# Private buffers for the last tile's rows, and an earlier place for three score chunks

**Profile.** The page is one execution under the profiler, slowest core; times in us unless marked ns, Lnnn a source line. Parts: engine busy times, 40 slices in busy tenths (PEclk is TensorE's granted clock), DMA queues, the critical chain, the costliest instruction groups (busy, mean ns, idle before and its releaser), DMA issues. The chain is left out here.

```text
span 1018.7 us, 15572 instructions
## 1 busy us (share of the span) xinstructions
PE 970.3 (95%) x5296; PEld 568.3 (56%) x5296; DVE 729.2 (72%) x1049; ACT 587.7 (58%) x993; POOL 427.9 (42%) x189
## 2 busy tenths in 40 slices
PE   2999999999999989999999999999799999999995
PEld 1444444444444435766667666666476666666662
DVE  6999999999999984455555555565534666766666
ACT  3888888888888842545555555565414323233332
POOL 8999999999999831000000000010100233323231
PEclk9999999999999999999999999999899999999998
DMA  4577767768867447769988889995386798888886
GB/s 162 178 227 255 246 217 257 249 215 262 254 214 230 138 130 262 228 190 258 301 292 295 292 288 301 348 287 175 134 335 208 231 322 294 304 287 295 296 294 213
DMA packets 130514, 253.72 MB, mean 249 GB/s; under 512 B 10577, under 2 KB 77009, under 8 KB 130449
## 3 DMA queue, kind: packets, MB, share of 16 engines
q1 hardware_dynamic: 129680, 250.77, 74.5%
q0 software_dynamic: 768, 2.10, 0.8%
HBM read 164.48 MB, written 83.89 MB: 244 GB/s over the span
## 5 line engine op out<-in xcount | busy, mean ns | idle before, releaser
L1189 PE MATMUL bank<-work 128*128 128x256 f32 (+1 forms) x992 | 237.0, 382 | 0.6 <-PEq L754 0.3
L1232 PE MATMUL bank<-work 128*128 128x512 f32 (+1 forms) x504 | 228.4, 596 | 2.6 <-DVE work L1325 2.6
L990 PE MATMUL bank<-work,ident 128*128 128x512 f32 x384 | 188.6, 614 | 20.4 <-DVE work L877 19.1
L1189 PEld LDWEIGHTS bank<-work 128*128 128x128 f32 x992 | 181.3, 190 | 35.4 <-issue 16.2
L1232 PEld LDWEIGHTS bank<-work 128*128 128x128 f32 x504 | 96.2, 191 | 97.8 <-issue 94.7
L1547 POOL TENSOR_TENSOR work<-work 128x1024 f32<-128x1024 f32 x30 | 70.7, 2357 | 186.4 <-DVE work L1378 186.4
L327 POOL DMA_INDIRECT work<-x_natural_scratch,gidx x16 | 14.8, 928 | 301.8 <-DVE gidx L301 298.2
L1300 DVE TENSOR_TENSOR work<-bank,sbias 128x256 f32<-128x256 f32 x64 | 27.1, 424 | 143.8 <-PE bank L1189 138.4
L990 PEld LDWEIGHTS bank<-work,ident 128*128 128x128 f32 x384 | 65.9, 191 | 105.8 <-issue 78.2
L990 PE MATMUL bank<-work 128*128 128x511 f32 x256 | 120.4, 593 | 0.0
L869 DVE SCALAR_TENSOR_TENSOR work<-work,decay 128x512 f32<-128x512 f32 x128 | 98.8, 830 | 0.0
(11 more groups left out here) (167 smaller groups left out, 1376.7 us busy)
## 6 DMA issues: line engine op xcount, KB each, us to landing
x_natural_scratch<-work SPq DMA_DIRECT2D x64, 512.0 KB, 5.1
work<-x_natural_scratch SPq DMA_DIRECT2D x64, 512.0 KB, 5.1
work<-in_kT SPq DMA_DIRECT2D x32, 512.0 KB, 3.8
work<-in_xT SPq DMA_DIRECT2D x32, 512.0 KB, 3.9
x0T_scratch<-work SPq DMA_DIRECT2D x32, 512.0 KB, 3.3
work<-x0T_scratch SPq DMA_DIRECT2D x32, 512.0 KB, 6.2
x1T_scratch<-work SPq DMA_DIRECT2D x32, 512.0 KB, 3.1
work<-x1T_scratch SPq DMA_DIRECT2D x32, 512.0 KB, 6.0
```

The source lines that it names most:

```text
L990: return nc.tensor.matmul(ps[:, at:at + n], w, v, start=start, stop=not start, skip_group_check=True)
L1189: last = nc.tensor.matmul(ps_s[p], xTb[p][:, c, :], Amat[:, i, :, c * 32:c * 32 + 32], start=(c == 0), stop=(c == NC - 1))
L1232: last = nc.tensor.matmul(ps_o[:, cols], attT[:, k * P:(k + 1) * P], Bmat[k][:, i, cols], start=(k == 0), stop=(k == 1), skip_group_check= ...
```

**Old kernel.**

| what | value |
| --- | --- |
| median of 3 runs | 1020.41 us (1019.72 to 1021.09) |
| the profiled execution: its time / its span | 1020.55 us / 1018.7 us |
| TensorE matmul busy | 970.3 us, 95% |
| VectorE busy | 729.2 us, 72% |
| ScalarE busy | 587.7 us, 58% |
| GpSimd busy | 427.9 us, 42% |
| mean DMA rate | 249 GB/s |
| first scores in the first tail's block / in the second's | 430.84 us / 780.93 us |
| TensorE waits before the transposes (L1201) for VectorE's L1337 | 2.6 us in 3 waits, longest 1.2 us |
| TensorE waits before the projection (L1232) for VectorE's L1325 | 2.6 us in 2 waits, longest 1.9 us |

**Reference program.**

```python
for _ in range(2):
    logits = rms(x, norm_pre_w) @ compete_w.T + compete_b
    vals, idx = top_k(swapaxes(logits, 1, 2), 4)
    written = einsum('bsk,bskd->bsd', softmax(vals), take(x @ write_w.T + write_b, idx))
    ws = rms(ws + written, norm_post_w)
    q = (x @ wq.T + bq).reshape(B, L, H, 64)
    kk, vv = ws @ wk.T + bk, ws @ wv.T + bv          # per head, 16 slots
    att = softmax(einsum('blhd,bshd->bhls', q, kk) * scale)
    ctx = einsum('bhls,bshd->blhd', att, vv).reshape(B, L, D)
    x = rms(x + ctx @ out_proj_w.T + out_proj_b, norm_post_w)
out = x_input + x
```

**Patch.** The last tile's residual rows and input rows get buffers of their own, `xr_last` and `xo_last`. Their loads are issued in the second tail behind the step for tile 7 and behind that for tile 15; the loads for tile 31 into the shared buffers are dropped. In the first iteration of both tails, seven score chunks of tile 1 instead of four stand ahead of the transposes of tile 0, and one instead of four behind them. All other iterations keep four and four.

```diff
+        xr_last, xo_last = cut(8192, C), cut(9216, C)
...
+                        if not first and b == 0:
+                            sp.dma_start(xr_last, xn_tiles[t][NT - 1, :, :]).then_inc(rows_last, 16)
+                        if not first and b == 1:
+                            sp.dma_start(xo_last, x[NT - 1, :, :]).then_inc(rows_last, 16)
...
                         for m in range(NT - 4, NT):
                             store(m, m % 2)
-                            if m + 2 < NT:
+                            if m + 2 < NT - 1:
                                 load_residual(m + 2, m % 2)
...
-                        for c in range(4 * part, 4 * part + 4):
+                        for c in range(at, to):
...
                     def body(m, p):
+
+                        before = 7 if isinstance(m, int) and m == 0 else 4
                         if exists(m + 1):
-                            scores(m + 1, 1 - p, 0)
+                            scores(m + 1, 1 - p, 0, before)
...
                         if exists(m + 1):
-                            scores(m + 1, 1 - p, 1)
+                            scores(m + 1, 1 - p, before, NC)
...
                     def last_rows(z):
 
-                        wait(dve, xr_in[1], NT * 16)
+                        dve.wait_ge(rows_last, 32)
...
-                            nc.vector.tensor_tensor(y[:, half], ps_o[:, half], xr[1][:, half], ALU.add)\
+                            nc.vector.tensor_tensor(y[:, half], ps_o[:, half], xr_last[:, half], ALU.add)\
...
-                        wait(dve, xo_in[1], NT // 2 * 16)
...
-                            nc.vector.scalar_tensor_tensor(z[:, half], z[:, half], stat[:, 2:3], xo[1][:, half],
+                            nc.vector.scalar_tensor_tensor(z[:, half], z[:, half], stat[:, 2:3], xo_last[:, half],
```

More of the change, by code:

```diff
@@ L1072, in tail @@
             else:
-                fin = tsem("final")
+                fin, rows_last = tsem("final"), tsem("last_rows_in")
                 last_o, last_y, last_z, last_sq, last_eps, last_fin = (
@@ L1182, in _, with scores @@
                 def _(pe):
-                    def scores(m, p, part):
+                    def scores(m, p, at, to):
                         i = m // NC
-                        if part == 0:
+                        if at == 0:
                             wait(pe, xT_in[p], (m // 2 + 1 + 16 * t) * 16)
                             wait(pe, bias_ok, m - 1)
-                        for c in range(4 * part, 4 * part + 4):
+                        for c in range(at, to):
                             last = nc.tensor.matmul(ps_s[p], xTb[p][:, c, :], Amat[:, i, :, c * 32:c * 32 + 32],
                                                     start=(c == 0), stop=(c == NC - 1))
-                        if part == 1:
+                        if to == NC:
                             last.then_inc(sc_ps, 1)
                     def body(m, p):
+                        before = 7 if isinstance(m, int) and m == 0 else 4
                         if exists(m + 1):
-                            scores(m + 1, 1 - p, 0)
+                            scores(m + 1, 1 - p, 0, before)
                         if exists(m):
```

**Outcome.** Change in run time: -0.4%.

The changed kernel takes 1016.08 us, the median of 7 runs (1015.0 to 1017.1). The kernel before takes 1020.41 us, also over 7 runs (1018.65 to 1022.81). The ratio is 0.996 with a 95% interval of 0.995 to 0.9971, so the change brings 4.3 us, between 3.0 and 5.1. The profiled execution took 1016.08 us, and its span is 1014.3 us against 1018.7 before.

A forecast was written before the change was run, and what follows sets the result against it. The prediction took TensorE to bound both tails, with VectorE and a load setting the end. Its terms, -3.2 - 2.1 + 0.7 = -4.6 us, gave 1015.8 us, between 1014.2 and 1018.2.

The forecast's parts named there:

- this largest term: End of the last tile: with rows loaded twenty tiles earlier, VectorE's first add stops waiting and everything behind it moves, -3.2 us.
- a few tenths for a wait on the store of tile 29: Last tile: this store must be back before its buffer is rewritten, which may return a few tenths of the end's gain.
- three more chunks fill the wait for the first attention weights: Start of the second tail: six more matmuls take 1.3 us and fill TensorE's wait, -1.05 us if row transfers move forward too.
- the first tail's term: Start of the first tail: three more chunks fill TensorE's wait for the first attention weights, -1.05 us, which should last.
- 0.5 us for the added load at tile 7: Second tail: the first added load may delay the next tile's rows; +0.5 us for this and for gain lost there.
- The four tiles late by 1.5 us each: Second tail, rival: the added load at tile 8 delays following row loads, stalling four tiles; 1022 us, chance of slower 0.03.

**Why the prediction was right, and where it was wrong.**

The time was forecast at 1015.8 us, between 1014.2 and 1018.2, and it is 1016.08. The main cause is the early load of the last tile's rows, which took 3.32 us off the end. The sum was right because this largest term was right, and, by luck, because two smaller errors cancelled.

1. The last tile's rows. Before, their load was issued behind the store of tile 29, and VectorE's first add of the last tile waited 3.28 us for it with its projection done. Loaded early, the rows are there: the time from the last projection's start to the end fell from 13.45 to 10.13 us, 3.32 of the 4.4 us by which the two profiled spans differ. With this part alone, the score chunks left at four and four, the kernel took 1017.97 us (ratio 0.9974), and the end took 10.07 us. With the whole change but the loads put back to their late place it took 1020.44 us (ratio 0.9995): the first add then waited 4.47 us, since it waited for the input rows too, and the end took 14.73 us. So it is the early issue that counts, not the buffers. The prediction had -3.2 us.

2. The prediction left a few tenths for a wait on the store of tile 29. That wait did not come: the multiply behind the first add followed at once.

3. For the second tail the prediction counted -1.05 us, by letting three more chunks fill the wait for the first attention weights. Measured, first scores to first projection went from 5.12 to 4.04 us, -1.08 us, and from the first to the last projection the tail took only 0.15 us more than before (219.35 against 219.20). This term held.

4. The step that failed is the first tail's term: another -1.05 us, of which the prediction said "in the first it should last". The first tail did gain 1.09 us at its start, and kept it for 295 us, to 730 us. There TensorE waits 4.18 us for VectorE, in the kernel before as in the changed one, and its clock falls to the lower level, 1.2 GHz. In the changed kernel it fell before TensorE resumed, in the kernel before 0.8 us after, and the same eighty matmuls took 6.90 us instead of 6.11. The second tail then started 350.10 us behind the first, against 350.09 before: in this pair of profiles nothing of the term was left. Over three profiled kernels with four chunks in the first tail and three with seven, the lead was 1.17 us in the mean ahead of these matmuls and 0.33 us behind them, and the second tail started 0.42 us earlier, with a spread of about 0.6 us. So the term was worth some tenths of a microsecond in the mean, not 1.05 us. With seven chunks in the second tail only, the kernel took 1016.40 us (ratio 0.9958), no more than the changed one (0.996) within the intervals. With TensorE's wait filled with nine matmuls whose result is not used, the clock stayed up, and 0.78 of 1.05 us did reach the second tail; a wait for gathered rows took the other 0.27 us. That the clock took most of the gain is shown in the traces, with one execution of each kernel; by how much the median execution suffers is not, since the times' intervals reach 1.0 to 1.6 us to either side.

   The Trainium skill, "TensorE: Matmul & The Clock Gate", section "Part 1: The HAM clock gate", says that "the default state is throttled, and activity releases the throttle". The trace agrees in part: the granted clock went to 0.50 after TensorE had idled, and was back at 1.00 at about 736 us with TensorE at work. But in the kernel before it stayed at 1.00 through the whole idle 4.18 us and fell only 0.8 us into the work.

5. The prediction gave back 0.5 us for the added load at tile 7 and for gain lost in the crowded tiles. That cost is not there: from the projection of tile 0 to that of tile 7 it was 50.63 us before, 50.66 after, and 50.68 with both loads moved to tile 23. The stall of about 0.8 us belongs to the transfers that were there already; the load only shifts it by one tile. The four tiles late by 1.5 us each, which the prediction named as the way to the other side, did not come either; the stall that it took as the model, at 828 us, made its tile only 0.80 us late (7.91 us behind the one ahead instead of 7.11). With the tenths of point 2 the prediction gave back 0.7 us, and the tail took only 0.15 us more. That hid half of the wrong term of point 4: 1.05 us too much gain against 0.55 us too much cost. Most of the rest was hidden by 0.16 us that the changed kernel was ahead at the first tail's start, for which the prediction had no term, and by 0.12 us more at the end.

**What to carry to other kernels.**

Look at the last tile by itself: a load that is fine in the steady state, where other tiles hide it, has nothing to hide behind at the end (here 3.28 us of waiting), and a buffer of its own lets it be issued early. A gain far from the end has to be followed to the next place where an engine idles; here it was whole for 295 us, and 25 us later all or most of it was gone. When an added transfer meets a crowded stretch, compare the whole stretch before and after: one stall that moves to another tile is not a cost.

**What the runs showed of the hardware that was not expected.**

TensorE's clock can fall after it has resumed work. In the kernel before, TensorE resumed at 731.25 us, and the granted clock was still 1.00 up to 732 us and 0.53 in the microsecond after that; in the changed kernel it fell while TensorE still waited (0.62 over 729 to 730 us, with work from 729.98 us on). The idle time was 4.18 us both times, but the stretch behind it took 23.87 us in the one and 24.91 in the other. Over six executions, one each of six kernels without the filling, it took 23.87, 23.91 and 23.97 us with four chunks in the first tail, and 24.45, 24.90 and 24.91 us with seven. Why the clock falls earlier against the work in the latter was not settled. Nine matmuls of no use, in time that TensorE would have waited anyway, kept the clock at its full level and brought the eighty matmuls from 6.90 to 4.52 us.
